# Splitting and turning the softmax row shifts of two dense attentions in fp16 instead of fp32

## Chip, cores and metric

The kernel runs on one core of one Trainium2 chip. The metric is device time in microseconds (us), one launch for the whole computation. Before the change three runs gave a median of 10492.82 us (10491.28 to 10494.37).

## What is computed

The reference passes a tensor of 4 samples x 128 channels x 64 x 64 positions through four layers. Two of them are dense attentions over all N = 4096 positions of a sample, and these alone are touched:

```python
# layer 0: one head
f = einsum('bcn,bcm->bnm', theta, phi)
a = softmax(f, axis=-1)
y = einsum('bnm,bom->bon', a, g)
# layer 1: four heads of 32 channels
scores = einsum('bhdn,bhdm->bhnm', q, k) * scale
attn = softmax(scores, axis=-1)
out = einsum('bhnm,bhdm->bhdn', attn, v)
```

A softmax over a row is kept in range by subtracting the row's maximum. That maximum, negated, is the row shift. Layers 2 and 3 (a sparse attention with convolutions, and a block-DCT convolution layer) stay as they are.

## The kernel before

One program loops over the four samples (`Fori(0, nb)` on each engine), and each sample passes 17 stages. After every stage all engines meet at a barrier (`stage_end`). Two stages are the dense attentions.

**Units.** A dense attention is cut into units. A unit of layer 0 is 1024 queries, so a sample has 4 of them; a unit of layer 1 is 512 queries of a pair of heads, so a sample has 16. Each unit has two phases. In phase A, TensorE makes 64 tiles of scores with 128 queries on the partitions and 512 keys along the row (`l0_tiles`, lines 341 to 344, and `l1_tile`, line 380). VectorE takes the maximum of each row of a tile (line 1128) into `MX`. In phase B, TensorE makes the scores again with the keys on the partitions (`l0_scores`, lines 351 and 352; `l1_scores`, line 388), 32 steps per unit. ScalarE takes the exponential (line 796), TensorE multiplies with the values and sums over the keys (line 359), and GpSimd adds part of the probabilities for the denominators (line 1060 in layer 0, line 1084 in layer 1).

**Order.** TensorE's order is written out by hand in `unit(...)`. Phase A of unit u+1 and phase B of unit u share one pass of 32 steps, and `TILE_PLAN` and `PAIR_PLAN` say how many tiles go into each step (none in the last three). So the first unit of each layer and sample has its phase A alone, 8 times in the program, and the other 72 units have theirs beside another unit's phase B: 3 x 4 in layer 0 and 15 x 4 in layer 1.

**The row shifts.** At the end of phase A, `maxima` on VectorE reduces the 8 partial maxima of each query to `NEG`, negated, for 128 queries x 8 blocks (line 1134). Three small operations then split it into a high and a low part that fp16 can hold: a cast to fp16, `N16` (1136), a cast back to fp32 into `NHL[:, :, 0]` (1138), and the difference `NEG - NHL[:, :, 0]` into `NHL[:, :, 1]` (1140). Each waits on `shift_step` for the one before it. The last one raises `shift_split`.

At step 30 of the 32, TensorE waits for `shift_split` and turns the shifts from the partitions into rows by 8 matmuls with an identity (line 449): the stationary operand is one block of `NHL`, 128 x 2 in fp32, the moving operand the 128 x 128 fp32 identity `k("ident")`. The first four fill one PSUM bank, the last four another. VectorE copies each bank, 2 rows x 512 columns, into two rows of the fp16 queries (line 1143); the matmuls of phase B then carry the shift as two more rows of the contraction. Behind the turn TensorE's queue goes on with the old unit's scores of step 31, its sums over the keys, and the first scores of the new unit (`first_scores`), which wait for both copies through `tile_free`.

**Start.** Before the loop VectorE writes a few constants and raises `setup_done` to 1. The consts tensor `K`, which holds the identity, and the first sample arrive by DMA. TensorE waits for `loaded` (32), `setup_done` (1) and then `x_loaded`. `SM` is the tensor of small scratch values in SBUF.

Of the kernel before, what the change touches and what calls it, by code (L numbers as in the profile page):

```python
# [6 lines left out]
FP16 = mybir.dt.float16  # L7
# [9 lines left out]
BLK = 128  # L17
# [68 lines left out]
def build(nc, x, weights, consts, out, nb=B):  # L86
    nc.disable_value_cache = True
    ctx = ExitStack()
    with ctx:
        def sb(name, shape, dt=FP32):  # L90
            return ctx.enter_context(nc.sbuf_tensor(name, shape, dt))
# [6 lines left out]
        DG = sb("DG", [128, 27 * 128])  # L98
        XIN = sb("XIN", [128, N])
        X = sb("X", [128, N])  # L100
        SM = sb("SM", [128, 512])
        ARENA = sb("ARENA", [128, 130 * 256 + 32])
        PS = ctx.enter_context(nc.psum_tensor("PS", [128, 8, CH], FP32))

# [4 lines left out]
        def k(name, p=128):  # L109
            a, n = CCOLS[name]  # L110
            return K[0:p, a:a + n]
# [31 lines left out]
        STAGE = [XIN[:, 2048 * i:2048 * (i + 1)].bitcast(FP16).rearrange("p (z half n) -> p z half n", z=2, half=2)  # L143
                 for i in range(2)]
        MX = SM[:, 0:64].rearrange("p (r m) -> p r m", r=8)
        NEG, N16 = SM[:, 64:72], SM[:, 72:76].bitcast(FP16)
        NHL = SM[:, 80:96].rearrange("p (r two) -> p r two", two=2)
        EPS5, EPS6 = SM[:, 96:97], SM[:, 97:98]
        ONES = SM[:, 128:256]

# [67 lines left out]
        setup_done = sem("setup_done")  # L218
# [107 lines left out]
        def _(pe):  # L326
            mm = nc.tensor.matmul
# [2 lines left out]
            pe.sem_inc(L0.sum_used, 1)  # L330
            pe.sem_inc(L1.sum_used, 1)
            pe.wait_ge(loaded, 32)
            pe.wait_ge(setup_done, 1)

            def l0_tiles(ua, t, col, banks):
                rows = slice(col + t // NCH * BLK, col + t // NCH * BLK + BLK)
# [80 lines left out]
            def unit(L, at, ua=None, a_tile=None, a_col=None, a_scores=None, ub=None, b_scores=None, b_col=None,  # L417
                     b_sums=None):

                t = 0

                def tiles(more):
                    nonlocal t
                    for _ in range(more):
                        if L is L0:
                            l0_tiles(ua, t, a_col, 4 if ub is None else 2)
                            t += 2
                        else:  # L430
                            pe.wait_ge(L.tile_free, ua * TILES + (t + 1))
                            a_tile(t, a_col).then_inc(L.tile_scored, 1)
                            t += 1

                def first_scores():
                    pe.wait_ge(L.tile_free, ua * TILES + (TILES + 2))
                    pe.wait_ge(L.p_ready, ua * STEPS + 1)
                    a_scores(0, a_col).then_inc(L.scored, 1)

                for s in range(STEPS):  # L440
                    planned = (PAIR_PLAN if L is L0 else TILE_PLAN)[s] if ua is not None else 0
                    tiles(min(planned, 1))
                    if ua is not None:
                        if s == STEPS - 2:
                            pe.wait_ge(L.shift_split, ua + 1)
                            for i in range(2):
                                pe.wait_ge(L.tile_free, ua * TILES + (65 + i))
                                for r in range(4):
                                    last = mm(PS[at:at + 2, i, r * BLK:(r + 1) * BLK], NHL[:, 4 * i + r, :], k("ident"),  # L449
                                              start=True, stop=True)  # L450
                                last.then_inc(L.tile_scored, 1)
                        if s == STEPS - 1 and (L is L0 or ub is None):
                            first_scores()
                    if ub is not None and s + 1 < STEPS:
                        pe.wait_ge(L.p_ready, ub * STEPS + (s + 2))
                        b_scores(s + 1, b_col).then_inc(L.scored, 1)
                    tiles(min(max(planned - 1, 0), 1))
                    if ub is not None:
                        b_sums(ub, s)
                    tiles(max(planned - 2, 0))  # L460
                if L is L1 and ua is not None and ub is not None:
                    first_scores()

            pe_at = [0]
            with pe.Fori(0, nb) as b:
# [7 lines left out]
                for j in range(NBLK):  # L473
                    o = PS[:, 4 + j // 8, (j % 8) * IC:(j % 8 + 1) * IC]
                    last = mm(o, XIN[:, j * BLK:(j + 1) * BLK], w("wg"), start=True, stop=True)
# [13 lines left out]
                for t in range(NCH):  # L489
# [3 lines left out]
                    at = IC * (t % 2)  # L493
# [35 lines left out]
                for j in range(NBLK):  # L529
                    if j % 4 == 0 and j >= 16:  # L530
                        pe.wait_ge(v1_free, b * (NBLK // 4) + (j // 4 - 3))
                    last = mm(PS[:, 4 + j // 4 % 4, (j % 4) * C:(j % 4 + 1) * C], XLN[:, j * BLK:(j + 1) * BLK],
                              w("wv"), start=True, stop=True)
# [30 lines left out]
                for t in range(NCH + 1):  # L564
# [6 lines left out]
                    if t >= 1:  # L571
# [3 lines left out]
                        for i in range(2):  # L575
                            last = mm(PS[:, 4 + (t - 1) % 2, :], w("fc2")[:, i * 128:(i + 1) * 128],
                                      HID[:, (t - 1) % 2, i, :], start=(i == 0), stop=(i == 1))
# [7 lines left out]
                for j in range(8):  # L585
                    last = mm(PS[:, 6 + j // 4, (j % 4) * C:(j % 4 + 1) * C], LL[:, j * BLK:(j + 1) * BLK],
                              w("q2")[:, 2 * C:3 * C], start=True, stop=True)
# [113 lines left out]
                for t in range(2):  # L701
                    for g in range(2):
                        last = mm(PS[:, 4 + t, :], w("proj2")[:, g * C:(g + 1) * C], O2[:, g, chunk(t)],
                                  start=(g == 0), stop=(g == 1))
# [6 lines left out]
                for o in range(3):  # L711
                    for t in range(2):
                        for g in range(3):
                            last = mm(PS[:, 2 * o + t, :], w("he_pw")[:, g * 384 + o * 128:g * 384 + (o + 1) * 128],
                                      Y1[g][:, chunk(t)], start=(g == 0), stop=(g == 2))
# [24 lines left out]
                for g in range(NCH + 2):  # L740
# [8 lines left out]
                    if 1 <= g <= NCH:  # L749
                        i = g - 1  # L750
# [358 lines left out]
        def _(dve):  # L1109
            v = nc.vector  # L1110
# [9 lines left out]
                v.memset(RANK[:, i:i + 1], i - 3.5)  # L1120
            dve.drain().then_inc(setup_done, 1)
            dve.wait_ge(loaded, 32)

            def maxima(L, u, at, rows_to, between=None, odd_steps=None, banks=2):

                for t in range(64):
                    dve.wait_ge(L.tile_scored, u * TILES + (t + 1))
                    v.tensor_reduce(MX[:, t // 8, t % 8:t % 8 + 1], PS[:, t % banks, :], AX.X, ALU.max).then_inc(L.tile_free, 1)  # L1128
                    if odd_steps is not None and t in (1, 5):
                        odd_steps(t == 5)  # L1130
                    if between is not None and t % 4 == 3:
                        between(t // 4)
                dve.wait_ge(L.tile_free, u * TILES + 66)
                v.tensor_reduce(NEG, MX, AX.X, ALU.max, negate=True).then_inc(L.shift_step, 1)
                dve.wait_ge(L.shift_step, u * 3 + 1)
                v.tensor_copy(N16, NEG).then_inc(L.shift_step, 1)
                dve.wait_ge(L.shift_step, u * 3 + 2)
                v.tensor_copy(NHL[:, :, 0], N16).then_inc(L.shift_step, 1)
                dve.wait_ge(L.shift_step, u * 3 + 3)
                v.tensor_tensor(NHL[:, :, 1], NEG, NHL[:, :, 0], ALU.subtract).then_inc(L.shift_split, 1)  # L1140
                for i in range(2):
                    dve.wait_ge(L.tile_scored, u * TILES + (65 + i))
                    v.tensor_copy(rows_to(i), PS[at:at + 2, i, :]).then_inc(L.tile_free, 1)  # L1143
# [668 lines left out]
```

## Time and profile before

| | |
|---|---|
| three runs, median | 10492.82 us |
| the profiled execution, its own time | 10492.5 us |
| its span, first to last instruction | 10490.7 us |
| mean granted TensorE clock | 0.855 of full |
| TensorE matmuls busy (PE) | 7660.2 us, 73% |
| VectorE busy (DVE) | 6926.3 us, 66% |
| ScalarE busy (ACT) | 4943.6 us, 47% |
| GpSimd busy (POOL) | 3407.5 us, 32% |

In the rows below PE is TensorE's matmuls, PEld its weight loads, L449 line 449 of the kernel. A matmul's record includes the pipeline's latency, so successive records overlap, and the distance between their starts is what one costs in a stream. An fp32 matmul leaves two records, each with a weight load of its own. The clock of TensorE is granted at one of two levels, 2.4 GHz (1.00) or 1.2 GHz (0.50). In the first sample the dense stage of layer 0 lies about between 45 and 470 us of the span, that of layer 1 about between 570 and 1650 us; the other samples repeat this some 2617 us later each.

### The profile page before, as it was taken

What the parts mean: (1) busy time and instruction counts of PE and PEld (TensorE: products, weight loads), DVE (VectorE), ACT (ScalarE), POOL (GpSimd) and SP (SyncE); (2) the same over time, 40 slices, a digit from 0 to 9 for tenths busy, and PEclk for the clock granted to TensorE, in tenths of its full rate; (3) what the DMA queues carried; (4) which work ended last, traced back from release to release, by engine and by line L of the source; (5) the groups of instructions that cost most, each with busy time, mean ns of one, the idle gap of its engine ahead of it and who ended that gap; (6) DMA issues with size and microseconds to landing.
All of it is one profiled execution on the core that took longest, in us unless ns stands there. A gap on an engine that the chain in (4) does not pass through costs nothing.

```text
span 10490.7 us, 127544 instructions
## 1 busy us (share of the span) xinstructions
PE 7660.2 (73%) x34952; PEld 2283.3 (22%) x34952; DVE 6926.3 (66%) x12076; ACT 4943.6 (47%) x6300; POOL 3407.5 (32%) x1547
## 2 busy tenths in 40 slices
PE   8889995337888999533698899953369889995336
PEld 2222221003222222100322222210032222221003
DVE  5367775886536777588653677758855367775885
ACT  3335554663333555476233355547623335555762
POOL 5635551000463555100046355510005635551000
PEclk9989998658998999865899899976689989997668
DMA  0010000000001000000000000000000000000000
GB/s 23 1 25 1 1 1 1 0 1 8 9 1 25 1 1 1 1 0 1 8 9 3 22 1 1 1 0 0 1 10 7 7 19 1 1 1 0 0 1 8
DMA packets 20441, 53.14 MB, mean 5 GB/s; under 512 B 6304, under 2 KB 6304, under 8 KB 18592
## 3 DMA queue, kind: packets, MB, share of 16 engines
q1 hardware_dynamic: 10656, 33.21, 1.0%
q10 hardware_dynamic: 9216, 12.60, 0.5%
q8 instruction: 326, 5.34, 0.2%
q14 instruction: 243, 1.99, 0.1%
HBM read 12.23 MB, written 8.39 MB: 2 GB/s over the span
## 4 chain that ended last, share of the span: by engine, by line
PE 53%; DVE 18%; issue 14%; ACT 7%; POOL 3%; DVEq 2%; ACTq 2%; DMA 0%; POOLq 0%; SPq 0%; PEldq 0%
PE PS L359 18%; PE PS L380 9%; DVE SM L1128 6%; PE PS L388 6%; POOL ARENA L1060 3%; ACT ARENA L796 2%; PE PS L341 2%; ACT XIN L934 2%; PE PS L351 2%; PE PS L352 1%; PE PS L449 1%; DVE XIN L1397 1%; PE PS L771 1%; PE PS L342 1%; DVE ARENA L1404 1%
## 5 line engine op out<-in xcount | busy, mean ns | idle before, releaser
L1128 DVE TENSOR_REDUCE SM<-PS 128x1 f32<-128x512 f32 x5120 | 3294.4, 685 | 1474.5 <-PE PS L380 894.1
L796 ACT ACTIVATE ARENA<-PS 128x1024 f32<-128x1024 f32 x2560 | 2609.3, 1023 | 3042.2 <-PE PS L388 1898.9
L1084 POOL TENSOR_TENSOR ARENA<-ARENA 128x1024 f32<-128x1024 f32 x896 | 2112.3, 2357 | 2284.4 <-ACT ARENA L796 1823.6
L380 PE MATMUL PS<-ARENA 96*128 96x512 f16 x4096 | 1599.9, 401 | 233.2 <-DVE SM L1128 135.8
L359 PE MATMUL PS<-ARENA 128*32 128x512 f32 (+1 forms) x10240 | 1653.8, 611 | 149.4 <-ACT ARENA L796 140.1
L934 ACT ACTIVATE XIN<-ARENA 128x1024 f16<-128x1024 f32 x1056 | 1197.2, 1136 | 480.8 <-DVE ARENA L1409 404.2
L1060 POOL TENSOR_TENSOR ARENA<-ARENA 128x1024 f32<-128x1024 f32 x480 | 1129.1, 2352 | 853.9 <-ACT ARENA L796 831.0
L388 PE MATMUL PS<-ARENA 98*128 98x512 f16 x4096 | 1231.6, 382 | 8.4 <-ACT ARENA L796 4.9
L1095 POOL MEMSET ARENA<- 128x1156 f32 x12 | 12.3, 1064 | 2591.7 <-DVEq L286 2591.7
L380 PEld LDWEIGHTS PS<-ARENA 96*128 96x128 f16 x4096 | 376.3, 97 | 2055.7 <-DVE SM L1128 1893.6
L359 PE MATMUL PS<-ARENA,SM 128*32 128x512 f32 (+1 forms) x4736 | 645.3, 603 | 18.3 <-POOL ARENA L1060 18.3
L606 PE MATMUL PS<-ARENA,K 128*96 128x512 f32 x256 | 164.8, 807 | 647.3 <-DVE ARENA L1308 573.3
L1334 DVE TENSOR_SCALAR_CACHE_REDUCE ARENA<-ARENA 128x1024 f16<-128x1024 f32 x480 | 582.4, 1276 | 15.5 <-issue 15.5
L388 PEld LDWEIGHTS PS<-ARENA 98*128 98x128 f16 x4096 | 379.4, 98 | 381.2 <-issue 118.2
L633 PE MATMUL PS<-ARENA 98*128 98x512 f16 x512 | 211.7, 547 | 342.4 <-DVE ARENA L1314 203.3
L642 PE MATMUL PS<-ARENA 128*32 128x512 f32 x1024 | 204.5, 884 | 312.6 <-DVE ARENA L1314 309.9
L359 PEld LDWEIGHTS PS<-ARENA 128*32 128x32 f32 (+1 forms) x10240 | 263.0, 113 | 750.1 <-issue 378.9
L351 PE MATMUL PS<-ARENA 128*128 128x512 f16 x1024 | 396.9, 388 | 3.5 <-DVE ARENA L1143 3.5
L352 PE MATMUL PS<-ARENA 66*128 66x512 f16 x1024 | 392.5, 383 | 0.0
L341 PE MATMUL PS<-ARENA 128*128 128x512 f16 x1024 | 348.9, 394 | 52.4 <-DVE SM L1128 27.3
L1314 DVE SCALAR_TENSOR_TENSOR ARENA<-PS,ARENA 128x1024 f32<-128x1024 f32 x256 | 296.8, 1216 | 54.5 <-ACT ARENA L961 51.3
L1397 DVE SCALAR_TENSOR_TENSOR XIN<-ARENA 128x1024 f32<-128x1024 f32 x256 | 324.4, 1272 | 2.8 <-issue 1.2
(266 smaller groups left out, 7805.2 us busy)
## 6 DMA issues: line engine op xcount, KB each, us to landing
ARENA<-XIN SPq DMA_DIRECT2D x192, 64.0 KB, 2.1
ARENA<-XIN ACTq DMA_DIRECT2D x192, 64.0 KB, 2.1
XIN<-x_dram SPq DMA_DIRECT2D x4, 2048.0 KB, 7.4
out_dram<-X SPq DMA_DIRECT2D x4, 2048.0 KB, 8.5
W<-weights_dram SPq DMA_DIRECT2D x1, 2211.5 KB, 8.5
K<-consts_dram SPq DMA_DIRECT2D x1, 1536.0 KB, 11.7
```

The lines of the kernel that those rows point to most:

```text
L341: mm(PS[:, first + i, :], QA[:, rows], KA[:, chunk((t + i) % NCH)], start=True, stop=False)
L351: mm(o, KA[:, s * BLK:(s + 1) * BLK], QA[:, cols], start=True, stop=False)
L352: last = mm(o, KB[0:66, s * BLK:(s + 1) * BLK], QB[0:66, cols], start=False, stop=True)
L359: last = mm(PS[rows * i:rows * i + rows, bank, :], lhs, rhs, start=first, stop=last_one)
L380: return mm(PS[:, t % 2, :], QS[h][0:96, bass.ds(col + r * BLK, BLK)], KS[h][0:96, chunk(m)], start=True, stop=True)
L388: last = mm(PS[:, 2 + 2 * (s % 2) + i, :], KS[h][0:98, s * BLK:(s + 1) * BLK], QS[h][0:98, bass.ds(col, CH)], start=True, stop=True)
L796: go(P[s % 4].rearrange("p (i n) -> p i n", i=2), PS[:, 2 + 2 * (s % 2):4 + 2 * (s % 2), :], ACT.Exp, scale=scale).then_inc(L.p_ready, 1)
L934: go(JUNK[2 + counts[0] % 2], SROW[:, t, :], ACT.Sign, bias=point[:, t:t + 1], scale=factor, accum_out=CNT[:, t:t + 1]).then_inc(act_count ...
L1060: nc.gpsimd.tensor_tensor(PSUMS[0], P[0] if s == 1 else PSUMS[0], P[s % 4], ALU.add).then_inc(L0.p_summed, 1)
L1084: nc.gpsimd.tensor_tensor(PSUMS[j % 3], P[2 * j % 4], P[(2 * j + 1) % 4], ALU.add).then_inc(L1.p_summed, 1)
L1128: v.tensor_reduce(MX[:, t // 8, t % 8:t % 8 + 1], PS[:, t % banks, :], AX.X, ALU.max).then_inc(L.tile_free, 1)
L1334: v.tensor_scalar(JUNK[counts[0] % 2], SROW[:, t, :], MID[:, t:t + 1], None, ALU.is_ge, ALU.add, accum_out=CNT[:, t:t + 1]).then_inc(dve_c ...
```

## The change

The shifts are split into two fp16 parts at once. The cast from `NEG` writes the fp16 high part directly into `NHL`, which is now fp16; the difference writes its fp16 low part beside it; `N16` and the cast back are gone, and `shift_step` counts two steps per unit. The turn multiplies the fp16 `NHL` with an fp16 copy of the identity. VectorE makes this copy once, after the consts have arrived, and TensorE waits for it at the start (`setup_done` 2). `SM` grows by 64 columns.

```diff
-        SM = sb("SM", [128, 512])
+        SM = sb("SM", [128, 576])
...
-        NEG, N16 = SM[:, 64:72], SM[:, 72:76].bitcast(FP16)
-        NHL = SM[:, 80:96].rearrange("p (r two) -> p r two", two=2)
+        NEG = SM[:, 64:72]
+        NHL = SM[:, 80:88].bitcast(FP16).rearrange("p (r two) -> p r two", two=2)
+        IDENT16 = SM[:, 512:576].bitcast(FP16)
...
-            pe.wait_ge(setup_done, 1)
+            pe.wait_ge(setup_done, 2)
...
-                                    last = mm(PS[at:at + 2, i, r * BLK:(r + 1) * BLK], NHL[:, 4 * i + r, :], k("ident"),
+                                    last = mm(PS[at:at + 2, i, r * BLK:(r + 1) * BLK], NHL[:, 4 * i + r, :], IDENT16,
...
             dve.wait_ge(loaded, 32)
+            v.tensor_copy(IDENT16, k("ident"))
+            dve.drain().then_inc(setup_done, 1)
...
-                dve.wait_ge(L.shift_step, u * 3 + 1)
-                v.tensor_copy(N16, NEG).then_inc(L.shift_step, 1)
-                dve.wait_ge(L.shift_step, u * 3 + 2)
-                v.tensor_copy(NHL[:, :, 0], N16).then_inc(L.shift_step, 1)
-                dve.wait_ge(L.shift_step, u * 3 + 3)
+                dve.wait_ge(L.shift_step, u * 2 + 1)
+                v.tensor_copy(NHL[:, :, 0], NEG).then_inc(L.shift_step, 1)
+                dve.wait_ge(L.shift_step, u * 2 + 2)
                 v.tensor_tensor(NHL[:, :, 1], NEG, NHL[:, :, 0], ALU.subtract).then_inc(L.shift_split, 1)
```

## Rows read from the trace of the kernel before

**Rows 1.** The chain that ended last, whole span: shares by line.

```profile
by line: PE PS L359 18.0%; issue 14.3%; PE PS L380 8.7%; DVE SM L1128 6.3%; PE PS L388 5.7%; POOL ARENA L1060 2.7%; ACT ARENA L796 2.3%; PE PS L341 2.0%; ACT XIN L934 1.9%; PE PS L351 1.8%; PE PS L352 1.5%; PE PS L449 1.5%; DVE XIN L1397 1.
```

**Rows 2.** Busy time by engine, dense stage of layer 1, first sample (stretch, length, busy us).

```profile
605.00:1650.00 1045.00, 958.41 (x5464) 254.29 (x5463) 724.73 (x1179) 538.01 (x545) 528.07 (x224) 0.98 0.00 1
```

**Rows 3.** Timeline, a unit of layer 1: start us, us, engine, line, [idle before <-releaser].

```profile
682.80 0.17 DVE L1140 TENSOR_TENSOR SM<-SM 128x8 f32<-128x8 f32 x1
...
683.70 1.91 PE L449 MATMUL PS<-K,SM 128*2 128x128 f32 x16
...
685.54 0.61 PE L388 MATMUL PS<-ARENA 98*128 98x512 f16 x2
...
689.12 0.60 PE L388 MATMUL PS<-ARENA 98*128 98x512 f16 x2
...
689.98 1.34 DVE L1128 TENSOR_REDUCE SM<-PS 128x1 f32<-128x512 f32 x2 [3.63 <-PE PS L380]
```

**Rows 4.** The chain that ended last over the same stretch, in order of time.

```profile
683.87 1.75 PE PS L449 x16
...
686.19 1.03 ACT ARENA L796
```

**Rows 5.** Timeline, a unit of layer 0 beside the one before it.

```profile
189.35 1.91 PE L449 MATMUL PS<-K,SM 128*2 128x128 f32 x16
...
190.45 2.34 POOL L1060 TENSOR_TENSOR ARENA<-ARENA 128x1024 f32<-128x1024 f32 x1 [0.18 <-POOL ARENA L1060]
...
193.17 0.10 PEld L351 LDWEIGHTS PS<-ARENA 128*128 128x128 f16 x1 [0.81 <-issue]
```

**Rows 6.** Timeline, the first unit of layer 0, phase A alone.

```profile
92.81 0.17 DVE L1136 CAST SM<-SM 128x8 f16<-128x8 f32 x1
93.02 0.17 DVE L1138 CAST SM<-SM 128x8 f32<-128x8 f16 x1
...
93.53 3.57 PE L449 MATMUL PS<-K,SM 128*2 128x128 f32 x16 [2.63 <-DVE SM L1140]
95.43 0.69 DVE L1143 CAST ARENA<-PS 2x512 f16<-2x512 f32 x1 [2.04 <-PE PS L449]
97.14 0.69 DVE L1143 CAST ARENA<-PS 2x512 f16<-2x512 f32 x1 [1.02 <-PE PS L449]
...
97.97 0.60 PE L351 MATMUL PS<-ARENA 128*128 128x512 f16 x1 [0.87 <-DVE ARENA L1143]
```

**Rows 7.** Line 449 in the first unit of layer 0, second sample (first and last start).

```profile
L449 PE MATMUL PS<-K,SM x16: 269/273/422, 2712.3 to 2714.3; 128*2 128x128 f32 x16
```

**Rows 8.** Timeline: fp16 matmuls, 512 columns; two small fp32 records; line 671 (ns, min/median/max).

```profile
203.88 0.38 PE L351 MATMUL PS<-ARENA 128*128 128x512 f16 x1
204.10 0.38 PE L352 MATMUL PS<-ARENA 66*128 66x512 f16 x1
...
1904.88 0.19 PE L671 MATMUL PS<-K,SM 128*1 128x1 f32 x2 [16.50 <-DVE SM L1438]
...
L671 PE MATMUL PS<-K,SM x32: 163/164/165, 1904.9 to 10200.1; 128*1 128x1 f32 x32
```

**Rows 9.** Line 449 in layer 1, first sample: duration ns min/median/max.

```profile
L449 PEld LDWEIGHTS PS<-K,SM x240: 85/85/86, 683.3 to 1590.5; 128*2 128x2 f32 x120
```

**Rows 10.** Line 1134 in two pairs of neighbouring units of layer 1 (first and last start).

```profile
L1134 DVE TENSOR_REDUCE SM<-SM x2: 220/220/220, 1003.4 to 1067.2; 128x8 f32<-128x64 f32 x2
...
L1134 DVE TENSOR_REDUCE SM<-SM x2: 220/220/220, 1132.2 to 1197.7; 128x8 f32<-128x64 f32 x2
```

**Rows 11.** Two stretches after 1132.2: length, PE busy, PEld, DVE, ACT, POOL, granted clock.

```profile
1139.90:1143.30 3.40, 1.91 (x8) 0.49 (x6) 2.54 (x4) 3.21 (x5) 0.00 (x0) 1.00 0.00 0
1143.30:1146.70 3.40, 3.36 (x12) 0.74 (x13) 1.48 (x3) 0.82 (x1) 2.35 (x1) 0.50 0.00 0
```

**Rows 12.** Timeline of the start: the consts and the first sample arrive.

```profile
13.11 1.28 ACT L839 ACT_TABLE_LOAD   x1 [13.11 <-DMA K<-consts_dram]
...
17.86 1.22 PE L471 MATMUL PS<-XIN,W 128*128 128x512 f32 x1 [17.86 <-DMA XIN<-x_dram]
```

## The prediction

> **What bounds the kernel now.** I read the chain of waits first, because the change touches small instructions whose busy share says nothing. The turn of line 449 holds 1.5% of the span on that chain [rows 1], some 157 us; the three small splits of VectorE are not among its larger shares. Next I asked which engine the dense stages lean on: in layer 1, PE is busy 958 us of 1045 and VectorE 725 [rows 2]. Then the timelines, for what stands on either side of a turn, since only that tells whether a shorter turn is a shorter unit. There are 80 turns and they come in two kinds.
>
> In 72 of them phase A runs beside another unit's phase B. VectorE's last split starts at 682.80 and lasts 0.17, while PE comes to the turn at 683.70 [rows 3]: VectorE is 0.7 us early, PE is late. The turn keeps PE until 685.54, when the old unit's last scores start; ScalarE then starts its exponential at 686.19 and lay idle for it. The chain has the turn with 1.75 us at just this place [rows 4]. The other 71 look alike; in layer 0 as well the turn starts behind PE's own sums [rows 5].
>
> In the other 8, phase A is alone. There PE waits 2.63 us for the split, and VectorE waits for the turn, so that every step from line 1134 to PE's first scores (line 351, at 97.97) stands in a row on the path [rows 6].
>
> **The change, part by part.**
>
> *The turn in the 72 units.* It makes 16 records now. They last 1.91 us together and the last one 0.27 (the median in rows 7), so 15 steps take 1.64 us, 0.109 each, and the next matmul starts 0.20 after the last record's start (1.84 in all) [rows 3]. In fp16 a call makes one record, as every fp16 line here does, so there are 8. No row has an fp16 matmul of 128 columns. Nearest is the one of 512: two starts lie 0.22 apart [rows 8], a quarter is 0.055. That an fp32 record of the same 128 columns takes 0.109, twice as long, with two per call, fits. From above, the bound is that 0.109 itself, a record no cheaper than now. From below, less than 0.055 I exclude: the same columns stream through. I take 0.055, the row nearest in type; the small weight loads should not show, because two records of line 671, each with its load, start only 0.19 - 0.164 = 0.026 apart [rows 8]. So the turn goes from 1.64 + 0.20 to 7 x 0.055 + 0.20 = 0.585 us, 1.255 less. (The 0.20 is a full weight load for the next scores; it could fall to 0.11, one step, which is 0.09 x 72 = 6.5 us more.) 72 x 1.255 = 90.4 us.
>
> A page of the Trainium skill, "TensorE: Matmul & The Clock Gate", section "Back-to-back issue gap", says that in a stream in which each matmul has its own weight load both set the distance, and gives some 81 ns for 128 columns. By that figure the step would be 0.081 and the term, an estimate, 72 x (1.64 - 0.57) = 77 us. The trace speaks against it for weights as narrow as these (0.026 apart, above), but at 1 column, not 2, so the mechanism stands among the rivals.
>
> *Does the time pass on?* Behind the turn PE's own queue follows, then ScalarE's exponential, which had been idle, so both move forward together. What could be late next are VectorE's two copies of 0.69: the first now waits for 4 fp16 matmuls. From rows 6 a copy starts 0.4 us after the start of its last matmul; so the copies end 0.165 + 0.4 + 2 x 0.7 + 0.1 = 2.1 us after the turn's start. In layer 0 the first scores that need them start 193.17 - 189.35 = 3.82 behind it [rows 5], 2.57 after the change; in layer 1, 689.12 - 683.70 = 5.42 [rows 3], then 4.17. The copies stay covered, by 0.5 and 2.1 us. GpSimd has one more addition behind the turn in layer 0, from 190.45 to 192.79 [rows 5]; PE reads its sum only after the step of 193.17, now 191.9, and four more calls of line 359, so I put no wait there. A wait in the new unit's first tiles is no different: VectorE stands idle 3.63 us before them [rows 3].
>
> *The 8 lone units.* PE runs at the half clock there: 15 steps in 3.57 - 0.42 = 3.15 us, 0.21 each [rows 6]. From turn start to line 351 now: 97.97 - 93.53 = 4.44. After: half of 0.21 per fp16 matmul, so the fourth starts at 0.32; the copy followed the eighth record's start by 0.41 (95.43 - 93.53 - 7 x 0.21), 0.1 of which was the longer record, so it starts at 0.62 and ends at 1.31. The second bank is ready by then, at 1.05. The second copy ends at about 2.05, line 351 follows 0.14 later: 2.19, which is 2.25 less. The dropped cast takes 93.02 - 92.81 = 0.21 off the path besides: 2.46 for each. In three of the eight the clock rises during the turn, which is up to 1.1 us shorter already [rows 7]; I take 0.7 less there. 5 x 2.46 + 3 x 1.75 = 17.5 us. In the other 72 units the dropped cast is worth nothing, as VectorE is early there.
>
> *The copy of the identity and the later wait.* The consts have landed by 13.11, the first sample at 17.86 [rows 12], and PE waits for both. One copy of 128 columns cannot take longer than the 0.69 of 512 [rows 6]: cost 0, hidden under the sample's DMA; without that cover 0.7 us, once. Writing fp16 at a stride instead of fp32 into `NHL`: the row of line 1136, also 8 elements with an fp16 result, has the same 0.17 as the others [rows 6], so 0.
>
> *Sum.* 90.4 + 17.5 = 108 us from the profiled execution's own 10492.5 us (span 10490.7): 10384.5. The median of the runs is 0.3 higher: 10385.
>
> *The clock.* Which stretches run at 1.2 GHz depends on how they fall. One at 0.50, like that at 1143.3 [rows 11], costs its unit 65.5 - 63.8 = 1.7 us [rows 10]. I count 9 such in the 60 later units of layer 1. Every unit moves in time, so some will go and others come: I allow 6 either way, 10 us.
>
> **The rivals.**
>
> *A. The weight loads set the step.* A turn's load lasts 85 ns [rows 9]; if each only starts with the matmul before it, 8 matmuls stand 0.085 apart. For it: today's step of 0.109 would hide a load of 0.085, so the trace of the turn cannot deny it. Against it: line 671. Gain 72 x (1.64 - 0.595) + 17.5 = 93 us: 10400. With 0.109, the upper bound, 72 x 0.87 + 16 = 79 us: 10414.
>
> *B. Hidden after all.* If VectorE set the length of a unit, the 90 us would vanish and the lone units' 17.5 remain: 10475, within 0.2%. VectorE's 725 of 1045 us [rows 2] and its idle time at the seam speak against it.
>
> *C. The turn stays as it is*, if a matmul with fp16 operands still made two records of 0.109. Only 8 x 0.21 us of casts go: 10491. Every fp16 line in the rows speaks against it.
>
> *D. Slower, through the clock.* The turn is dense PE work next to a thin place: in 1139.9 to 1143.3 PE is busy 1.91 of 3.40 us, and the clock falls to 0.50 behind it [rows 11]. If with 1.2 us less of dense work every such seam fell, one stretch per unit would take back 72 x 1.7 = 122 us, 14 more than is won; two per unit, 245: 10630. It decides from 108 / 1.7 = 64 new stretches on, and is slower by over 0.2% from 76. Against it: the thin place begins some 6 us after that unit's turn and does not hold it. The same page of the Trainium skill, Part 1, has activity as what releases the throttle; that is the direction of this rival.
>
> **How the numbers follow.** Forecast (step 0.055): 0.68. A 0.22, B 0.05, C 0.02, D 0.03, of which two thirds end beyond 0.2% slower. 0.2%, 21 us, is about what a measurement of this kernel can tell from no change. Faster by more: the forecast and A together, with a part of B where the lone units gain more, 0.93. Within: most of B, C, a third of D: 0.05. Slower: 0.02. The range: low end 10385 - 6.5 - 10 = 10368; high end A at 0.085 with 10 us of unlucky clock, nearly its bound at 0.109: 10412.
>
> **What would show it.** Line 449 with 640 records, 8 per turn, starts 0.055 apart in the 72 units and 0.107 in the lone ones; from the turn's start to line 388 0.6 us instead of 1.84; no releaser from VectorE on PE there; units of layer 1 1.25 us shorter (62.5 for 63.8); line 351 about 2.2 us after the start of the lone turn. Wrong would be a step of 0.08 or more (A), a new wait of lines 351 or 388 for line 1143, or units as long as before with a shorter turn (B), or many more stretches at 0.50 (D).

## The result, and the profile after

The changed kernel takes 10388.89 us (median of 4 runs, 10380.15 to 10415.37); the kernel before, on the same chip, 10492.85 (10491.28 to 10494.37). The ratio is 0.9906, with a 95% interval of 0.989 to 0.9921. 10385 had been forecast, with 10368 to 10412 as the range. The profiled execution took 10380.15 us.

The page of the changed kernel, first lines of the span and of busy time:

```profile
span 10378.4 us, 126106 instructions
...
PE 7559.5 (73%) x34312; PEld 2213.1 (21%) x34312; DVE 6905.0 (67%) x11997; ACT 4943.5 (48%) x6300; POOL 3407.6 (33%) x1547
```

PE is busy 100.7 us less than before (7660.2), and the span is 112.3 us shorter, which fits the chain of waits: it had the turn on the path.

The turn is now line 450 (line 449 before), the copies are line 1144, the difference line 1141, the scores of the old unit line 389, the first scores of layer 0 line 352. The timeline after, in three places: the first lone unit of layer 0, which answers to [rows 6]; the first lone unit of layer 1; and a unit of layer 1 beside another one, which answers to [rows 3]:

```profile
91.41 0.17 DVE L1139 CAST SM<-SM 128x8 f16<-128x8 f32 x1
91.62 0.17 DVE L1141 TENSOR_TENSOR SM<-SM 128x8 f16<-128x8 f32 x1
...
91.93 0.62 PE L450 MATMUL PS<-SM 128*2 128x128 f16 x8 [2.43 <-DVE SM L1141]
92.35 1.29 DVE L1144 CAST ARENA<-PS 2x512 f16<-2x512 f32 x2 [0.56 <-PE PS L450]
...
93.79 0.61 PE L352 MATMUL PS<-ARENA 128*128 128x512 f16 x1 [1.24 <-DVE ARENA L1144]
...
611.35 1.01 PE L450 MATMUL PS<-SM 128*2 128x128 f16 x8 [1.54 <-DVE SM L1141]
...
611.97 1.31 DVE L1144 CAST ARENA<-PS 2x512 f16<-2x512 f32 x2 [0.76 <-PE PS L450]
...
613.42 1.03 PE L389 MATMUL PS<-ARENA 98*128 98x512 f16 x2 [1.06 <-DVE ARENA L1144]
...
672.21 0.17 DVE L1141 TENSOR_TENSOR SM<-SM 128x8 f16<-128x8 f32 x1
...
673.31 0.61 PE L450 MATMUL PS<-SM 128*2 128x128 f16 x8
...
673.74 1.31 DVE L1144 CAST ARENA<-PS 2x512 f16<-2x512 f32 x2 [1.36 <-PE PS L450]
...
673.85 0.61 PE L389 MATMUL PS<-ARENA 98*128 98x512 f16 x2
...
677.43 0.61 PE L389 MATMUL PS<-ARENA 98*128 98x512 f16 x2
```

In the unit at 672.21 the split ends at 672.38 and PE comes to the turn at 673.31, so PE is still the late one. From the turn to the next scores it takes 0.54 us where it took 1.84. The two copies end at 675.05, and the first scores that need them start at 677.43: covered by 2.4 us. In the lone units there is one cast less, the first scores start 1.86 us after the turn in layer 0 (4.44 before [rows 6]) and 2.07 in layer 1, and PE waits there for line 1144, as it did.

The chain of waits over the joint unit, which answers to [rows 4]:

```profile
673.48 0.45 PE PS L450 x8
673.92 0.55 PE PS L389 x2
...
674.50 1.03 ACT ARENA L797
```

The turn's piece went from 1.75 to 0.45 us, 1.30 less, and ScalarE's exponential follows as before: the chain runs through the same places and no new wait stands in it.

All turns by their line, and two units of layer 1, each from its final row maximum to that of the next (line 1137, line 1134 before; durations in ns, then first and last start), which answer to [rows 7, 10]:

```profile
L450 PEld LDWEIGHTS PS<-SM x640: 79/84/129, 91.9 to 9328.4; 128*2 128x2 f16 x160
L450 PE MATMUL PS<-SM x640: 216/219/315, 91.9 to 9328.5; 128*2 128x128 f16 x160
...
L1137 DVE TENSOR_REDUCE SM<-SM x2: 220/220/220, 988.6 to 1051.1; 128x8 f32<-128x64 f32 x2
...
L1137 DVE TENSOR_REDUCE SM<-SM x2: 220/220/220, 1114.8 to 1177.4; 128x8 f32<-128x64 f32 x2
```

There are 640 records, 8 per turn, and a unit takes 62.5 us where it took 63.8 [rows 10].

**Where the time went.** A unit's length is the distance from its final row maximum to that of the next unit. 8 such distances in the span hold a lone turn, 64 hold a joint one; the last unit of each stage (8) has its joint turn in the rest. The sums, worked out from the starts of that instruction in each profile (us):

| kernel profiled | 8 lone | 64 joint | rest | span |
|---|---|---|---|---|
| before | 627.6 | 4394.1 | 5469.0 | 10490.7 |
| after | 612.1 | 4303.4 | 5462.9 | 10378.4 |
| after, run again (e0) | 614.9 | 4302.8 | 5469.5 | 10387.2 |
| e3, old turn in the 72 | 614.8 | 4399.7 | 5467.8 | 10482.3 |
| e4, old turn in the 8 | 624.2 | 4303.5 | 5465.4 | 10393.1 |
| e5, 128-column loads | 614.1 | 4302.8 | 5467.2 | 10384.1 |
| e8, PE filled in the lone phases | 599.4 | 4300.1 | 5446.5 | 10345.9 |
| e10, e8 with the old lone turn | 610.2 | 4301.2 | 5442.6 | 10353.9 |
| e11, before with e8's filling | 610.1 | 4394.3 | 5455.7 | 10460.1 |
| e12, eight added matmuls alone | 611.8 | 4303.1 | 5467.6 | 10382.5 |

An undisturbed joint unit is 1.30 us shorter in each layer (96.48 to 95.18 in layer 0; 63.83 to 62.53 and 65.05 to 63.75 in layer 1), 72 x 1.30 = 93.6 us. The joint column fell by 90.7, 7.5 more than 64 x 1.30 = 83.2: two late units per sample that stood at about 65.4 behind a half clock [rows 10, 11] are now 62.5, while one early unit per sample now takes about 64, where an undisturbed one takes 62.5. The lone column fell by 15.5 (12.8 in e0). The rest fell by 6.1, where its 8 turns would give 10.4 (in e0 it did not fall): 4.3 and 10.9 us less than that came out of other stages. In sum 93.6 + 15.5 + 7.5 - 4.3 = 112.3 us; for e0 it is 93.6 + 12.8 + 8.0 - 10.9 = 103.5.

### The profile page after: what moved, and what is told of

Same layout as the page of the kernel before. It is cut to its first block, busy times and chain, and to the rows that moved or that the text cites. A ratio compares the mean times of both kernels' runs of the same rounds, so it can differ in the third digit from the quotient of the medians.

```text
span 10378.4 us, 126106 instructions
## 1 busy us (share of the span) xinstructions
PE 7559.5 (73%) x34312; PEld 2213.1 (21%) x34312; DVE 6905.0 (67%) x11997; ACT 4943.5 (48%) x6300; POOL 3407.6 (33%) x1547
## 4 chain that ended last, share of the span: by engine, by line
PE 52%; DVE 18%; issue 15%; ACT 7%; POOL 3%; DVEq 2%; ACTq 2%; DMA 0%; POOLq 0%; SPq 0%; PEldq 0%
PE PS L360 18%; PE PS L381 9%; DVE SM L1131 6%; PE PS L389 6%; POOL ARENA L1061 3%; ACT ARENA L797 2%; PE PS L342 2%; ACT XIN L935 2%; PE PS L352 2%; PE PS L353 2%; DVE XIN L1398 1%; PE PS L772 1%; PE PS L343 1%; DVE ARENA L1405 1%; ACTq L874 1%
## 5 line engine op out<-in xcount | busy, mean ns | idle before, releaser
L1096 POOL MEMSET ARENA<- 128x1156 f32 x12 | 12.3, 1064 | 2591.0 <-DVEq L287 2591.0
```

## The experiments

The ratios are to the kernel before on the same chip. The kernels of e0, e1, e2 and e7 ran on one chip, those of e3 to e5 on another, e8 to e10 on a third, e11 and e12 on a fourth; across chips a difference of some us means little.

| run | median us (range) | ratio, 95% interval |
|---|---|---|
| e0_again | 10390.66 (10383.38 to 10392.62) | 0.9906, 0.9891 to 0.9921 |
| e1_turn_twice | 10430.87 (10426.92 to 10432.57) | 0.9945, 0.9931 to 0.9959 |
| e2_third_step | 10377.30 (10372.77 to 10390.07) | 0.9893, 0.9878 to 0.9908 |
| e7_turn_behind_scores | 10376.32 (10373.15 to 10379.47) | 0.9894, 0.9879 to 0.9909 |
| e3_old_turn_in_72 | 10480.57 (10475.79 to 10485.78) | 0.9988, 0.9979 to 0.9997 |
| e4_old_turn_in_8 | 10391.55 (10384.45 to 10394.95) | 0.9902, 0.9886 to 0.9917 |
| e5_128_columns | 10382.69 (10378.87 to 10386.28) | 0.9894, 0.9879 to 0.9909 |
| e8_filled_lone | 10346.47 (10344.35 to 10347.74) | 0.986, 0.9844 to 0.9877 |
| e9_filled_and_moved | 10341.06 (10338.93 to 10342.72) | 0.9856, 0.984 to 0.9873 |
| e10_filled_old_turn_in_8 | 10357.91 (10354.18 to 10361.64) | 0.9872, 0.9856 to 0.9889 |
| e11_before_filled | 10462.82 (10455.73 to 10465.19) | 0.9971, 0.996 to 0.9983 |
| e12_eight_fillers | 10382.61 (10379.01 to 10384.38) | 0.9894, 0.9879 to 0.9909 |

**e0: the changed kernel once more.**

> The changed kernel itself once more, as the base of the other runs and for the spread of its runs (10380 to 10415 us where the kernel before kept within 3 us). If the spread comes from where the stretches of half clock fall, its median lies at 10385 to 10400, its runs differ by some 10 to 30 us, and a profile with a longer span shows a lower mean granted clock with the same number of instructions and the same distances in line 450 (0.055). If it came from the turn itself (a split that is late in some runs), the distances from the turn's start to line 389 (0.54) would vary instead.

10390.66, within the spread of the first result. Its profile shows the same joint units, but in two samples the half clock behind layer 1's lone turn lasts longer. Two stretches there (length, busy time of PE, PEld, DVE, ACT, POOL, granted clock, DMA share, GB/s):

```profile
613.50:626.80 13.30, 12.55 (x36) 2.69 (x37) 6.03 (x9) 6.29 (x6) 4.69 (x2) 0.50 0.01 1
626.80:640.10 13.30, 12.82 (x72) 3.40 (x72) 9.81 (x16) 7.17 (x7) 7.36 (x4) 1.00 0.00 1
```

and the same place in the profile taken first of the changed kernel:

```profile
613.40:621.40 8.00, 7.62 (x21) 1.76 (x22) 3.22 (x5) 4.24 (x4) 2.35 (x1) 0.50 0.01 2
621.40:629.40 8.00, 7.29 (x43) 1.97 (x41) 6.42 (x11) 4.88 (x5) 4.72 (x2) 1.00 0.00 1
```

PE is busy 94 to 95% of the time at 0.50 in both; once it lasts 8 us, once 13.3, and the unit then takes 63.2 instead of 61.2 us. So one kernel gives both.

**e1: each turn issued twice**

```diff
-                                for r in range(4):
+                                for r in (0, 1, 2, 3, 0, 1, 2, 3):
```

> Each fp16 matmul of the turn is issued twice, 16 instead of 8. If the turn lies on the path and costs what its records say, 8 x 0.055 = 0.44 us more in each of 72 units, 32 us, and 8 x 0.2 to 0.4 in the lone units: 34 us (30 to 37) longer than the changed kernel. If the gain of the turn is hidden (rival B), only the lone units show: 2 to 3 us. If the weight loads set the step (rival A), 8 x 0.085 x 72 = 49 us and more.

10430.87, 40.2 over e0, where 30 to 37 had been expected. The units went from 62.52 to 62.97, 63.74 to 64.19, 95.18 to 95.63: 0.45 for 8 more records, 0.056 each, 72 x 0.45 = 32 us. The lone stretches, from the final row maximum to the first scores, gave 4.4 more in sum. What is left goes with more units that hold a half-clock stretch, like the second of these two units of the same kind (65.1 us, where the undisturbed first takes 62.9):

```profile
L1137 DVE TENSOR_REDUCE SM<-SM x2: 220/220/220, 868.7 to 931.6; 128x8 f32<-128x64 f32 x2
...
L1137 DVE TENSOR_REDUCE SM<-SM x2: 220/220/220, 995.8 to 1060.9; 128x8 f32<-128x64 f32 x2
```

**e2: the third split step comes back, the turn stays in fp16**

```diff
-                v.tensor_tensor(NHL[:, :, 1], NEG, NHL[:, :, 0], ALU.subtract).then_inc(L.shift_split, 1)
+                v.tensor_copy(HI32, NHL[:, :, 0]).then_inc(L.shift_step, 1)
+                dve.wait_ge(L.shift_step, u * 3 + 3)
+                v.tensor_tensor(NHL[:, :, 1], NEG, HI32, ALU.subtract).then_inc(L.shift_split, 1)
```

> The fp16 turn stays; the split takes three steps on VectorE again (the cast back to fp32 is put in and the difference taken from it). If VectorE is early in the 72 units and on the path in the 8 lone ones, 8 x 0.21 = 1.7 us longer than the changed kernel, which the time can hardly show but the lone units in the trace can (0.21 more from line 1137 to the turn); the split ends 0.2 us later in the 72 units and the turn starts where it did. If the dropped cast were worth its time everywhere, 80 x 0.21 = 17 us longer.

The trace gives what the step costs: joint units unchanged to 0.01 us, 0.20 in each lone stretch (2.83 for 2.63 and 3.05 for 2.85), 1.6 us in all. The median is 13 us below e0 all the same; the runs that made it had a mean clock of 0.856 to 0.857 (0.852 to 0.854 in e0). A step that adds 1.6 us cannot save 13, and those runs left no profile: what gave them the higher clock stays open.

**e3 and e4: the two halves of the change, each alone.** In e3 the old fp32 turn stays in the 72 joint units and the fp16 turn is in the 8 lone ones (which keep the third step); e4 is the reverse.

```diff
-                                    last = mm(PS[at:at + 2, i, r * BLK:(r + 1) * BLK], NHL[:, 4 * i + r, :], IDENT16,
-                                              start=True, stop=True)
+                                    wide = ub is not None
+                                    last = mm(PS[at:at + 2, i, r * BLK:(r + 1) * BLK], (NHL32 if wide else NHL)[:, 4 * i + r, :],
+                                              k("ident") if wide else IDENT16, start=True, stop=True)
```

In e4 the condition is the opposite:

```diff
-                                    wide = ub is not None
+                                    wide = ub is None
```

> The 72 units that run beside another unit turn in fp32 again (16 records), the 8 lone units in fp16; all splits take three steps. If the gain of the 72 is 1.30 us each, as the units' distances say, the time goes back by 72 x 1.30 = 94 us: 10470 to 10490, with units of layer 1 of 63.83 and 65.05 us. If most of the gain came from the lone units or from the split, it stays below 10430.

> Only the 8 lone units turn in fp32 again, after three steps of splitting; the 72 turn in fp16. By the traces of before and after, the stretch from line 1137's reduction to the first scores goes from 2.63 and 2.85 back to 4.4 to 5.4 us in these 8, 17 to 19 us in sum, and the 72 keep 62.52 and 63.74 us: 10400 to 10415 in the median. If the lone units' gain were swallowed by the clock behind them (a shorter lone turn means more work at the half clock), the stretches in the trace change but the time stays within 8 us of the changed kernel.

e3 is 12.3 us faster than before, 0.9988 (0.9979 to 0.9997). Its joint units are those of before, as this pair shows (63.8, as in [rows 10]), and its lone column is 12.8 us lower:

```profile
L1141 DVE TENSOR_REDUCE SM<-SM x2: 220/220/220, 1001.6 to 1065.4; 128x8 f32<-128x64 f32 x2
```

The lone stretches themselves are 41.15 - 23.56 = 17.6 us shorter in sum, so 4.8 us do not arrive. In e4 they are as long as before (40.4, against 21.9 in e0), 18.5 longer than in e0; the lone column is only 9.3 longer, the rest 4.1 shorter, and the median 0.9. So e4 lies below the 10400 to 10415 that a gain passed on in full would have given. By the medians of e4 and e0 the lone turn would be worth nothing; by the column it is worth half of what its stretch shows, in e3 nearly three quarters. The median cannot tell 9 us from the changes in the rest of the span, which came to 6.6 us between two profiles of the same kernel (after and e0). Against e5 (below), on e4's own chip and with lone stretches like e0's (22.0), e4 is 8.9 us slower in the median and 10.1 longer in the lone column, again about half.

**e5: the weight load of the turn, 128 columns wide instead of 2.** The 2 columns stand in a window of zeros.

```diff
-                                    last = mm(PS[at:at + 2, i, r * BLK:(r + 1) * BLK], NHL[:, 4 * i + r, :], IDENT16,
+                                    last = mm(PS[:, i, r * BLK:(r + 1) * BLK],
+                                              NHLW[:, 128 + 2 * (4 * i + r) - at:256 + 2 * (4 * i + r) - at], IDENT16,
                                               start=True, stop=True)
```

> The stationary operand of the turn is widened from 2 to 128 columns (zeros around the two), the moving one is unchanged. If a weight load only hides behind the matmul before it while it has few columns, the step grows from 0.055 to 0.08 to 0.11: 72 x 7 x 0.025 to 0.055 = 13 to 28 us longer than the changed kernel. If the load is hidden whatever its width, the step stays at 0.055 and the time within 5 us.

All turns by their line:

```profile
L451 PEld LDWEIGHTS PS<-SM x640: 95/98/152, 93.0 to 9334.3; 128*128 128x128 f16 x160
L451 PE MATMUL PS<-SM x640: 219/219/314, 93.0 to 9334.3; 128*128 128x128 f16 x160
```

A load now lasts 98 ns (84 with 2 columns), and yet 456 of the 560 distances within a turn are 55 or 56 ns. One in each of the 76 turns at the full clock is 63 to 67, and the 28 of layer 1's lone turns, at the half clock, are 79 to 107. Units of layer 1 stay 62.53 and 63.75 us, and the median is 8 us below that of e0, on another chip. So the load of one matmul lies beside the matmuls before it at either width, but for some 0.01 us per turn, and rival A falls.

**e7: the turn of layer 1 one place later, behind the next scores.** Then ScalarE's exponential need not wait for it.

```diff
-                        if s == STEPS - 2:
+                        if s == STEPS - 2 and (L is L0 or ub is None):
...
                         b_scores(s + 1, b_col).then_inc(L.scored, 1)
+                        if s == STEPS - 2 and L is L1 and ua is not None:
+                            turn()
```

> In layer 1 the turn is moved behind the old unit's scores of step 31 in PE's queue (60 units; layer 0 and the lone units as they are). If PE waits about 0.3 us for the exponential of step 31 at the seam, that exponential starts 0.54 us earlier and the wait goes: 60 x 0.3 = 18 us (12 to 24) shorter than the changed kernel; the copies of line 1144 stay covered, as the first scores come over 3 us later. If the seam is bound by something else (the turn itself, or the copies now too late), no change, or 60 x 0.5 = 30 us longer where the copies become the wait.

14.3 us under e0. The units went from 62.52 to 62.15 and from 63.74 to 63.38, 0.37 x 60 = 22 us, but two or three per sample stand at 63.7 to 64.2 behind a half clock. The timeline of a joint unit:

```profile
673.27 0.61 PE L389 MATMUL PS<-ARENA 98*128 98x512 f16 x2
...
673.81 0.44 PE L446 MATMUL PS<-SM 128*2 128x128 f16 x5
673.91 1.02 ACT L802 ACTIVATE ARENA<-PS 128x1024 f32<-128x1024 f32 x1 [1.42 <-PE PS L389]
...
674.23 1.31 DVE L1149 CAST ARENA<-PS 2x512 f16<-2x512 f32 x2 [1.98 <-PE PS L446]
```

The exponential now starts 0.1 us after the turn's start, where it came 1.2 us after it (673.31 and 674.50). So 0.37 of the 0.54 us goes. Why 0.17 stays is not shown; that PE, nearly full, still has to do the turn's work is the likely reason.

**e8, e9, e10: keeping PE busy in the lone phases.** Layer 1's lone phase runs at 0.50 throughout, and the half clock lasts on behind the lone turn. In e8 one 512-column matmul is added behind each tile of layer 1's lone phase and eight ahead of the wait for the split, in both layers; nobody reads their results. e9 adds e7's move to it (the diff of e7), e10 puts the old lone turn into e8 (the diff of e4).

```diff
                             a_tile(t, a_col).then_inc(L.tile_scored, 1)
                             t += 1
+                            if ub is None:
+                                filler(1)
...
                         if s == STEPS - 2:
+                            if ub is None:
+                                filler(8)
                             pe.wait_ge(L.shift_split, ua + 1)
```

> The changed kernel with fillers in the 8 lone units: in layer 1 each tile of the lone phase A is followed by one more matmul of 512 columns into an unused bank, and in both layers 8 such matmuls stand ahead of the wait for the split; their results are read by nobody. If what the lone turns won was given back because PE then ran its first 5 to 13 us behind the turn at the half clock, the clock stays at 1.00 over the seam, the distance from the lone reduction to the next one falls from 60.6 to 63.2 us to about 57 to 58.5 in layer 1 and from 92 to about 89 to 90 in layer 0, and the time is 15 to 30 us shorter than the changed kernel. If the clock has nothing to do with it, the distances stay and the fillers cost nothing or a few us.

> The same fillers together with the turn moved behind the scores of step 31 in layer 1 (the run with the moved turn gained some 14 us of the median, 22 by the units' distances). If the two are independent: 10345 to 10365 us, shorter than either alone. If the thinner seams of the moved turn let the clock fall in more units, a part of it goes, and it stays within 8 us of the filled one.

> The fillers with the fp32 turn and three split steps in the 8 lone units. With the clock at 1.00 the lone fp32 turn costs less than at the half clock: about 3.4 us from its start to the first scores instead of about 1.8, plus 0.2 for the third step, so 8 x 1.7 = 13.6 us longer than the filled kernel with the fp16 turn, and now all of it in the time, as the clock has nothing left to give back. If it is still swallowed, the two lie within 5 us.

e8 is 10346.47, 44 us under e0 and more than expected. Against e0 the profile has 15.4 us less in the lone column, 2.8 in the joint one, and 23 in the rest. Most of those 23 are the lone phase of layer 1 itself, which the expectation had left out: from its first reduction to the final one it takes 39.4 to 40.2 us, 44.52 before and after, 18.7 us in four samples. Thirty us of that phase in e8:

```profile
570.00:600.00 30.00, 30.00 (x101) 5.67 (x100) 30.00 (x52) 0.00 (x0) 0.00 (x0) 1.00 0.00 1
```

and in e12 (below), where nothing is added between the tiles:

```profile
570.00:600.00 30.00, 25.91 (x44) 4.44 (x43) 27.85 (x44) 0.00 (x0) 0.00 (x0) 0.50 0.00 0
```

The clock is 1.00 for 0.50, and VectorE gets through 52 reductions instead of 44 in the same time. VectorE's idle time there (2.15 us of the 30) is gone too. PE waits for VectorE to free a bank ahead of the tiles in both, and VectorE reads what PE has written, so the length of a tile's matmul stands in this loop. In e8 it is 0.39 us, in e12 0.61:

```profile
585.08 0.39 PE L381 MATMUL PS<-ARENA 96*128 96x512 f16 x1
...
605.70 0.61 PE L381 MATMUL PS<-ARENA 96*128 96x512 f16 x1
```

With 101 records PE does more than twice the work, half of it for nothing, and the phase is shorter.

Behind the lone turn the clock stays up in layer 0, and the four lone distances are 89.5 us, as expected. These are 5.43 us from the first scores on, in the changed kernel and in e8:

```profile
93.79:99.22 5.43, 5.43 (x14) 1.56 (x16) 1.29 (x2) 1.15 (x2) 0.00 (x0) 0.50 0.00 2
...
94.31:99.74 5.43, 5.43 (x24) 1.63 (x24) 2.00 (x4) 2.05 (x2) 1.14 (x1) 1.00 0.00 2
```

In layer 1 the turn itself is at 1.00 in all four samples. Two distances are 59.0, but the other two are 60.6 and 62.8: there a stretch at 0.50 begins 5 to 7 us behind the row maximum.

e9 is 5.4 us faster still (10341.06), and the fastest of all here. The move is not worth its 22 us on top: units of 62.2 stand beside some of 63.5 to 63.8, three in three samples and one in the last, like the second one here:

```profile
L1153 DVE TENSOR_REDUCE SM<-SM x2: 219/220/220, 787.4 to 850.8; 128x8 f32<-128x64 f32 x2
...
L1153 DVE TENSOR_REDUCE SM<-SM x2: 219/220/221, 850.8 to 914.5; 128x8 f32<-128x64 f32 x2
```

(the first is of the other parity, undisturbed at 63.38). e10 is 11.4 us slower than e8. Its lone turn in layer 0, with the clock up:

```profile
91.69 0.17 DVE L1158 TENSOR_TENSOR SM<-SM 128x8 f32<-128x8 f32 x1
...
92.00 1.91 PE L464 MATMUL PS<-K,SM 128*2 128x128 f32 x16 [0.80 <-DVE SM L1158]
...
94.77 0.39 PE L354 MATMUL PS<-ARENA 128*128 128x512 f16 x1 [0.87 <-DVE ARENA L1162]
```

The fp32 turn takes 1.91 us there, not 3.57 [rows 6], so the lone stretches differ by only 30.5 - 22.4 = 8.1 us in sum. The lone column differs by 10.8 and the median by 11.4 (13.6 expected). In layer 0, where no half clock follows the turn in either profile, the stretches differ by 4.5 us and the lone distances by 4.5 (362.5 and 358.0): with the clock up, all of the stretch arrives. In layer 1 the distances differ by 6.2 us and the stretches by 3.7, but there a stretch at 0.50 still follows in all four samples of e10 and in two of e8. Without the added matmuls, 15.5 or 12.8 of 19.2 arrived.

**e11: the same filling in the kernel before.**

> The kernel before, with the same added matmuls in the lone phases as e8_filled_lone (their results are read by nobody). Theory (the 72 turns are worth 1.30 us each whatever the clock does in the lone phases, and the lone part arrives once the clock is held up, 11 us by e10_filled_old_turn_in_8): the distance to e8_filled_lone's 10346 is 94 + 11 = 105, so 10451, from 10445 to 10458; units of layer 1 stay 63.8 and 65.1 us. Rival (the added matmuls gain because the changed kernel has the clock trouble, and the kernel before does not): 10480 or more.

10462.82, 0.9971 (0.996 to 0.9983), so the filling is worth 29 us to the kernel before as well, and the rival falls. But the distance to e8 is 116 us, not 105. The lone column differs by 10.7, as expected; the joint one by 94.2, 11 more than 64 x 1.30. The excess is in late units like this one, 65.4 us long as in [rows 10], which e8 doesn't have:

```profile
L1145 DVE TENSOR_REDUCE SM<-SM x2: 220/220/220, 1122.2 to 1187.6; 128x8 f32<-128x64 f32 x2
```

e3 and e4 say the same: with the old joint turn (e3) such units of 65.3 to 65.4 stand in every sample, with the new one (e4) in none. So that shift of half-clock stretches belongs to the shorter joint turn, not to what happens in the lone phases.

**e12: only the eight matmuls ahead of the wait.** The diff is against e8.

```diff
                             t += 1
-                            if ub is None:
-                                filler(1)
```

> The changed kernel with only the eight added matmuls ahead of the wait for the split, none behind the tiles of the lone phase. Theory (two gains add up in e8_filled_lone: some 18 us from a faster lone phase in layer 1, the rest from a clock that does not stay at half behind the lone turn): the lone phase of layer 1 keeps its 44.5 us, and if eight matmuls are enough to have the clock up behind the turn, the time is 10390 - 26 = 10364. Rival 1 (the clock behind the turn is set by the whole lone phase, so eight matmuls at its end do nothing): 10385 to 10395. Rival 2 (the gain was the clock alone, wherever the matmuls stand): 10346.

10382.61: the theory's 10364 is missed by 19, and rival 1 is the nearest. It splits by layer. In layer 0 the eight do all that they do in e8: the four lone distances sum to 358.0 in both, 367.3 in e0. In layer 1 the phase keeps its 44.5 us, and the eight run at the half clock and stand in the way:

```profile
607.50 3.62 PE L430 MATMUL PS<-ARENA 96*128 96x512 f16 x8
...
608.93 0.17 DVE L1150 TENSOR_TENSOR SM<-SM 128x8 f16<-128x8 f32 x1
...
611.05 1.01 PE L459 MATMUL PS<-SM 128*2 128x128 f16 x8
```

The split is ready at 609.10 and the turn starts 1.95 us later. In all four samples a stretch at 0.50 follows 7 to 9 us behind the row maximum, and layer 1's lone distances sum to 253.8, 247.6 in e0. There the gain of e8 takes the matmuls between the tiles.

## Why the prediction came out as it did, step by step

**The bound.** PE is late at the turn of the joint units and everything behind it moves forward with it: borne out by the chain (1.75 to 0.45) and by units 1.30 us shorter. The copies stay covered, by 2.2 to 2.4 us in layer 1 and 0.7 to 0.8 in layer 0 (2.1 and 0.5 predicted), and nothing of the 1.30 is lost.

**The 72 turns: 90.4 us predicted, 93.6 measured.** The step of 0.055 is exact. The term was 0.045 us per turn too small, because the gap to the next matmul fell from 0.20 to 0.15 where the sum kept it; the text had allowed for it, up to 6.5 us. The Trainium skill, "TensorE: Matmul & The Clock Gate", section "What you observe" of Part 1, gives some 56 ns between 128-column matmuls at the high clock and 107 at the low one. The trace agrees with 55 to 56 (e5: 456 of 560) and 107 (lone turn of layer 1). The figure of 81 ns that the Trainium skill gives for a stream with a load each, in the same page's section "Back-to-back issue gap", on which rival A leaned, is not what these runs show in turns of 8 matmuls, with loads of 2 columns or of 128.

**The 8 lone units: 17.5 us predicted, 19.2 in the stretch, and here two steps failed.** First, the clock of the lone turns was misread. "Half of 0.21 per fp16 matmul" was taken for all eight. It holds in layer 1 only; in layer 0 the turn ran at 0.055, since the clock falls only after it, 1.2 to 2.3 us behind the final row maximum in the first profile, where the turn starts 0.78 behind it. And in the three turns of layer 0 in which the prediction had the clock rise, it fell: the one of [rows 7], in the kernel before, starts at the full clock and ends at half.

```profile
2712.26:2713.43 1.17, 1.17 (x11) 0.92 (x12) 0.10 (x1) 0.00 (x0) 0.00 (x0) 1.00 0.00 0
2713.43:2714.60 1.17, 1.17 (x7) 0.52 (x5) 0.59 (x1) 0.00 (x0) 0.00 (x0) 0.50 0.00 0
```

These three gained 1.7 to 2.3 us in the stretch (1.75 predicted), the other lone unit of layer 0 2.8 and those of layer 1 2.6 (2.46 predicted). Second, the sum let the whole gain pass on to the end. The lone turn now ends sooner, but the half clock does not end sooner by as much: the matmuls that follow run at 0.50 for longer. In layer 0 the half-clock time behind the first scores is 5.4 to 6.5 us per sample, 3.5 to 4.6 before. So 15.5 us arrived in the first profile, 12.8 in the second; e3, the lone part alone, is worth 12.3 us in the median. e8 and e10 show in layer 0 that it is the clock: held up, the difference of the stretches arrives in full (4.5 us of 4.5). In layer 1 it was not held up in every sample, and the account there rests on the same reading without so clean a test.

**The edits costed at nothing.** The copy of the identity is done long before it is needed, as the timeline of the start of the changed kernel shows:

```profile
12.44 0.23 DVE L1124 CAST SM<-K 128x128 f16<-128x128 f32 x1 [10.78 <-DMA K<-consts_dram]
...
17.35 2.08 PE L472 MATMUL PS<-XIN,W 128*128 128x512 f32 x2 [17.35 <-DMA XIN<-x_dram]
```

The dropped cast is worth 0.20 in each lone unit (e2) and nothing in the others; the strided fp16 writes last 0.17, as before.

**The clock allowance of 10 us either way.** Its size was about right, its make-up not: the late stretches of layer 1 were a gain (7.5 and 8.0 us), other stages a loss (4.3 and 10.9), with the lone units' 3.7 and 6.5 on top. That the median came within 4 us of the forecast is in part luck: to the 108 predicted, the first profile adds 3.2 (turns), 1.7 (lone stretches) and 7.5, and takes off 3.7 and 4.3, which makes 112.3; in e0 the same terms make 103.5. Why the other stages, whose code is the same, differ by 6.6 us between two profiles of one kernel, and what made one run take 10415.37 (mean clock 0.849, without a profile), stays open.

**The rivals.** A fell by the step of 0.055 and by e5. B, hidden after all, fell by the units, and e3 shows what it would have left: 10480.57, against 10475. C fell by the 640 records. D fell: one early stretch per sample came and two late ones went. But its mechanism, time given back to the clock, is at work on a small scale behind the lone turns.

## What to carry to other kernels

A small fp32 matmul against an identity, in the middle of a full TensorE, is worth a row of its own in the search: here its 16 records of 0.109 us became 8 of 0.055, and the time won passed on because the engine that fed it was early. Ask of every saving on a serial path what clock the work behind it gets; of a shorter serial stretch ahead of dense work, a fifth to a half was given back here. Where TensorE and another engine wait for each other in turn over small tiles, and TensorE runs at the half clock, adding matmuls that nobody reads can shorten the phase; try it and read the granted clock.

## What the hardware showed that was not expected

- Loads of 128 x 128 fp16 weights, 98 ns each, stand beside matmuls started every 55 to 56 ns; one step in each turn of 8 is some 0.01 us longer (e5).
- A phase that VectorE fills to 93% (27.85 of 30 us) went from 44.5 to some 40 us with TensorE's clock at 1.00 instead of 0.50, and more work for TensorE: a tile's matmul lasts 0.39 us instead of 0.61, and VectorE's reductions start some 0.60 us apart instead of 0.695 (44.5 / 64) (e8, e12).
- Nearly full PE work, 94% busy, stayed at the half clock for 8 us in one profile and 13.3 in another, in the same place of the same kernel.
